# Causal attention written out for four batches in place of a loop over three and a last one

## The diff under test

The helper that repeats the body for the batches is a Python loop in place of an engine loop. The body is written into each of the five instruction streams four times, in place of twice (once in the loop, once behind it). All batch numbers are constants, so no wait and no address is computed from a register. The bodies themselves are unchanged, and the fourth is built with `last` true as before.

```diff
-        def batches(eng, body):
-
-            with eng.Fori(0, B - 1) as b:
-                body(b, False)
-            body(B - 1, True)
+        def batches(body):
+
+            for b in range(B):
+                body(b, b == B - 1)
...
-            batches(sp, body)
+            batches(body)
...
-            batches(pe, body)
+            batches(body)
```

More of the change, by code:

```diff
@@ L603, in body @@
                         combine(b * G + G - 1, (G - 1) % 2)
-            batches(dve, body)
+            batches(body)
             dve.wait_ge(s_sums, 16)
@@ L646, in body @@
                         act.activation(o_sb[:, c, :], o_ps[:, :], ACT.Copy).then_inc(s_o, 1)
-            batches(act, body)
+            batches(body)
         @block.gpsimd
@@ L703, in body @@
                             split_max(b * G + g + 1)
-            batches(pool, body)
+            batches(body)
 RING = 4
```

## The program it belongs to

```python
B, S, E = x.shape                       # 4, 1024, 128; 16 heads of 8
q, k, v = (shape_heads(y) for y in (x @ Wq.T, x @ Wk.T, x @ Wv.T))
q = q * cos + rotate_half(q) * sin
k = k * cos + rotate_half(k) * sin
scores = einsum('bhqd,bhkd->bhqk', q, k) * HEAD_DIM ** -0.5
scores = where(triu(ones((S, S)), k=1), -inf, scores)
out = einsum('bhqk,bhkd->bhqd', softmax(scores), v) @ Wo.T
```

## The kernel as it stood

| what | value |
|---|---|
| time, median of three runs | 1285.48 us |
| profiled execution | 1286.3 us, span 1284.6 us |
| TensorE matmul busy | 919.9 us, 72% |
| VectorE busy | 835.0 us, 65% |
| ScalarE busy | 659.4 us, 51% |
| scores (L491) | 721 matmuls in the trace, 232.2 us |
| score blocks for the maxima (L511) | 1152 matmuls, 221.1 us |
| values (L538) | 1536 matmuls, 166.5 us |
| row maxima (L586) | 576 reduces on VectorE, 362.1 us, from 93.7 us to 556.5 us |

### Profiler output for the unedited kernel

How to read it: one execution, slowest core, us unless ns; L and a number is a source line. 1 busy time by engine, 2 the same in 40 slices (tenths; PEclk the granted TensorE clock), 3 DMA queues, 4 the chain that set the end, 5 groups by cost and what they waited for, 6 DMA issues and landing times. The chain is left out here.

```text
span 1284.6 us, 22587 instructions
## 1 busy us (share of the span) xinstructions
PE 919.9 (72%) x5995; PEld 533.8 (42%) x6043; DVE 835.0 (65%) x2097; ACT 659.4 (51%) x1357; POOL 270.2 (21%) x347
## 2 busy tenths in 40 slices
PE   5548999899989999984242069913568999733990
PEld 3223344344434444421232059912326776622880
DVE  5649688678868788841784034429448999786127
ACT  2330777677757777775010034512268999621541
POOL 3450222222222222220243700054000000022001
PEclk9776899999989999998665579966788999956995
DMA  9433022112111111002702112211040000000002
GB/s 216 142 114 96 10 75 79 59 45 65 56 56 56 55 55 56 31 26 76 234 1 88 53 46 57 60 53 29 1 156 9 15 14 10 2 2 0 1 1 66
DMA packets 50790, 72.75 MB, mean 57 GB/s; under 512 B 7820, under 2 KB 36108, under 8 KB 47756
## 3 DMA queue, kind: packets, MB, share of 16 engines
q1 hardware_dynamic: 48652, 67.44, 17.2%
q0 software_dynamic: 2048, 4.20, 1.1%
HBM read 41.08 MB, written 24.38 MB: 51 GB/s over the span
## 5 line engine op out<-in xcount | busy, mean ns | idle before, releaser
L586 DVE TENSOR_REDUCE p_block_max<-p_sq 128x4 f32<-128x512 f32 x576 | 362.1, 684 | 97.2 <-PE p_sq L511 97.2
L620 ACT ACTIVATE p_probs<-p_st 128x512 f32<-128x512 f32 (+3 forms) x768 | 333.4, 500 | 118.6 <-PE p_st L491 107.1
L491 PE MATMUL p_st<-q_operands,k_operands 128*128 128x512 bf16 (+3 forms) x721 | 232.2, 329 | 17.1 <-ACT p_probs L620 8.9
L511 PE MATMUL p_sq<-k_operands,q_operands 96*128 96x128 bf16 (+3 forms) x1152 | 221.1, 285 | 6.7 <-DVE p_block_max L586 4.5
L538 PE MATMUL p_o_ps<-p_probs,v_with_ones 128*32 128x512 f32 (+3 forms) x1536 | 166.5, 506 | 0.6 <-ACT p_probs L620 0.6
L491 PEld LDWEIGHTS p_st<-q_operands,k_operands 128*128 128x128 bf16 x768 | 73.5, 97 | 176.1 <-ACT p_probs L620 141.1
L511 PEld LDWEIGHTS p_sq<-k_operands,q_operands 96*128 96x128 bf16 x1152 | 102.4, 101 | 72.2 <-DVE p_block_max L586 16.8
L681 POOL TENSOR_SCALAR_AFFINE_SELECT p_probs<-p_probs 128x512 f32<-128x512 f32 x128 | 81.2, 634 | 173.4 <-ACT p_probs L620 169.9
L1147 ACT ACTIVATE p_hT<-p_h_ps,ln_b 128x128 f32<-128x128 f32 x160 | 45.6, 368 | 109.7 <-PE p_h_ps L1107 109.2
L1440 PEld LDWEIGHTS p_y_ps<-VP,p_pT 128*128 128x128 f32 x512 | 62.6, 199 | 34.3 <-ACT p_pT L1484 28.6
L1440 PE MATMUL p_y_ps<-VP,p_pT 128*128 (+1 forms) x512 | 68.5, 289 | 11.3 <-DVE Y L1548 4.9
(11 more groups left out here) (204 smaller groups left out, 1440.4 us busy)
## 6 DMA issues: line engine op xcount, KB each, us to landing
q_operands<-q_parts SPq DMA_DIRECT2D x48, 192.0 KB
k_operands<-k_parts SPq DMA_DIRECT2D x48, 192.0 KB
heads_out<-p_o_sb SPq DMA_DIRECT2D x32, 256.0 KB, 2.3
w_all<-in_w SPq DMA_DIRECT2D x2, 2048.0 KB, 15.4
f_w<-in_f_w SPq DMA_DIRECT2D x2, 2048.0 KB, 9.9
q_parts<-p_split SPq DMA_DIRECT2D x4, 768.0 KB, 3.5
k_parts<-p_split SPq DMA_DIRECT2D x4, 768.0 KB, 3.5
sorted_in<-p_zeros SPq DMA_DIRECT2D x1, 2560.0 KB, 11.7
```

The source lines that it names most:

```text
L491: pe.matmul(st[(GH * s + h) % ST_RING][:, 0:w], K4[:, g, h, kb * P:(kb + 1) * P], Q4[:, g, h, q0:q0 + w], start=True, stop=True).then_inc( ...
L511: mm = pe.matmul(bank[:, at * P:(at + w) * P], Q4[0:96, g, h, qb * P:(qb + 1) * P], K4[0:96, g, h, kb * P:(kb + w) * P], start=(r == 0 and ...
L586: dve.tensor_reduce(slots[:, g % 2, u // len(MAX_BANKS), :, :, :].rearrange("p i k s -> p (i k s)")[:, slot:slot + 3 * step + 1:step], sq[ ...
L620: act.activation(PT[:, s % 3, h, 0:w], st[(GH * s + h) % ST_RING][:, 0:w], ACT.Exp, scale=SCALE).then_inc(s_exp, 1)
```

## A guess before measuring

TensorE was taken to set the pace in causal attention. Removing two jumps back at 6.7 us each takes off 13.4 us, with nothing else counted, giving 1272.0 us, range 1268.0 to 1276.5.

## Measured

The kernel now needs 1.4% less time.

| | before | after |
|---|---|---|
| median of six runs | 1285.51 us | 1267.62 us (1265.03 to 1268.56) |
| profiled execution, and its span | 1286.3, 1284.6 us | 1265.03, 1263.3 us |
| attention, first to last copy of o | 452.45 us | 438.07 us |
| mean granted clock | 0.853 | 0.856 |

The changed kernel takes 0.9859 of the time before (95% interval 0.9843 to 0.9874), 17.9 us less. The profiled execution after is the fastest of its six, so its span is 21.3 us shorter than before; the medians are the better guide.

A forecast was written before the change was run, and what follows sets the result against it.

The forecast's parts named there:

- Where the time would go: Causal attention, where the loop jumps back: TensorE idles 3.67 us and its clock drops to 0.79 over 16 us.
- straight code and constant waits: Causal attention's steady pace: neither moves it, as written-out batch four has 468 matmuls in 60 us against 471 looped.
- The price of a jump: Attention loop: 9.32 us across the jump against 2.64 at the exit, so 6.7 us each, 13.4 for two.
- the check by counting matmuls over 16 us: First jump: 74 TensorE matmuls where the steady pace would give 126; the missing 52 are 6.6 us.
- should only start earlier: Stages behind attention: they were to begin sooner, with no gain of their own counted.
- Whose pause it is: Jump back in attention: all 6.7 us lie on TensorE, thus on the path that sets the stage's end.
- The rival that straight code outruns the loading of instructions: Four attention bodies in a row: TensorE pauses cost 6.7 us each; four give about 1299 us; chance of slower 0.02.

## Looking back

### Why the prediction was right on the jumps and short in the size

**Main cause of the outcome.** The loop over three batches jumped back twice, and each time the instruction streams of TensorE and ScalarE stood still for 4 to 6 us. Written out, attention takes 438.1 us in place of 452.5, and 14.3 of those 14.4 us are the two places where the jumps stood: the copies of o on either side lay 16.40 and 15.91 us apart, now 9.01. With one of the two jumps put back, a hole of 7.0 us came back at its place and nowhere else. With each batch in a loop of a single pass, so that loops are entered but none jumps back, the kernel took 1268.45 us, as fast as the change (1267.62). That it is the jump, and not arithmetic with register values, shows in the records of the branch instructions, which the trace holds though the views of the profile leave them out. In the kernel before, TensorE's branch back is recorded as lasting 4.07 and 4.16 us, at the loop's exit 0.08 us; ScalarE's next instruction of any kind comes 4.9 and 5.9 us behind its branch, at the exit 0.07 us. The passes themselves ran no slower with register values: 104.64 us from the first to the last copy of a batch, against 104.75 us with constants.

**Where the time would go: right on the jumps.** The prediction put the gain in attention at the pause behind each jump and the lowered clock after it, and said that straight code and constant waits would not change the steady pace. The trace after has 127 matmuls at a clock of 1.00 in 16 us where there were 74 at 0.79, and 468 in 60 us of steady work, before 471.

**The price of a jump: 6.7 us predicted, 7.39 and 6.90 measured.** It was read by comparing the second jump with the loop's exit up to the next mask load. That point, 379.44 us, was too early, as the clock was still low there: TensorE's mean clock was 0.73 from 378 to 382 us and 1.00 only in the four microseconds behind. And the first jump was dearer than the second, which the check by counting matmuls over 16 us, 6.6 us, did not show. The two jumps gave 14.3 us and all of attention 14.4, so this term was 1.0 us short (14.4 for 13.4).

**That the stages outside attention "should only start earlier": wrong, and the larger miss.** It stands for a gain of zero there. The medians leave 3.5 us there: 17.9 less the 14.4 of attention. With it the kernel came to 1267.6 us, 0.4 us below the range. Two of the places can be seen, both in code that the change didn't touch. The matmuls of the mixture of experts, each row with its first and last start, first before, then after:

```profile
L1107 PE MATMUL p_h_ps<-p_xin,p_w_tile x320: 275/275/582, 749.7 to 837.0; 128*128 128x128 f32 x160
```

```profile
L1106 PE MATMUL p_h_ps<-p_xin,p_w_tile x320: 274/275/583, 732.5 to 818.4; 128*128 128x128 f32 x160
```

That is 87.3 us before and 85.9 after. The way from the routing's result to the first of these matmuls took 49.6 us before and 48.8 after. In the three kernels whose VectorE, GpSimd and SyncE streams kept the loop over three batches the stretch of matmuls took 87.3 to 87.4 us, with a single jump 86.8, and in the four where these streams were written out 85.8 to 86.5. All the time outside attention sorts the same way: 833 to 836 us in the first three, 829 to 832 us in the other five. That speaks for an effect of where in the streams the later code stands, but it was not isolated: most of these are single runs, the groups lie 1 to 7 us apart, and the start of the kernel alone varies by 2 us (first copy of o at 142.36 to 144.41 us) in no order that the form of the streams explains. Nor does the part behind attention sort so cleanly: 687.7 to 689.5 us in the first three, but 687.0 where TensorE's stream alone looped and 682.7 to 684.7 in the other three without a loop in these streams. What makes these 3.5 us stays open.

**Whose pause it is: told wrongly.** The prediction laid the 6.7 us on TensorE, whose 3.67 us of unexplained idle time is the plainest row. But with TensorE's stream written out and the other four in the loop, the kernel took 1288.16 us, nothing gained, and the holes were 7.5 and 8.2 us. With ScalarE's stream alone in the loop they were 7.6 and 6.8 us, with TensorE's alone 5.6 and 5.7. So the pauses run side by side and the one that ends last counts: ScalarE's, 5.1 us and another 1.6 us a moment later. In the trace before it stood in these two rows behind the second jump:

```profile
376.80 0.38 ACT L620 ACTIVATE p_probs<-p_st 128x256 f32<-128x256 f32 x1 [5.59 <-PE p_st L491]
...
378.73 1.30 ACT L620 ACTIVATE p_probs<-p_st 128x256 f32<-128x256 f32 x4 [1.55 <-issue]
```

ScalarE started 2.6 us after TensorE (374.21 us), and the view put its wait down to TensorE, though the scores had been ready for the last 2.2 us of it. Which pause is the longer is not fixed: with the one jump put back, TensorE stood still for 5.06 us itself and ScalarE followed 1.2 us later, for a hole of 7.0 us. The other three streams hardly paused: at both jumps of the kernel before, the next instruction of VectorE, GpSimd and SyncE came 0.2 to 0.3 us behind the branch. Their passes are also the shortest (306, 210 and 114 recorded instructions, against 470 of ScalarE and 1308 of TensorE, its matmuls not counted); that this is the reason was not tested. The sum for attention came out nearly right because it was read across the whole hole.

**The rival that straight code outruns the loading of instructions: did not happen.** In attention after, no distance between two copies of o is over 19.5 us, the steady one of a group's longer half, though the operand transfers are the same. The packets of instructions in the profile's two queues for them went down, 46 to 39 and 44 to 38, with more code to load, as they would if nothing is loaded twice going straight. With TensorE's stream alone in the loop they were 46 and 38, with ScalarE's alone 39 and 47. The Trainium skill, in "Runtime: NRT & Kernel Launch", section "Instruction fetch mechanics", says that instructions are fetched ahead in sequence only, and that a taken branch to a place outside the window held by the engine waits for a DMA fetch of the place. By that rule the streams stop at the jump and not at the exit, and the trace of TensorE and ScalarE agrees: 4.16 and 5.9 us at the branch of the second jump, 0.08 and 0.07 us at the loop's exit.

**What makes a jump so dear.** Three things add up. The streams stand still for about 3 us even with few transfers in flight: with the operands of each batch's last group not loaded, TensorE paused for 3.22 and 2.85 us, and ScalarE's next instruction came 2.6 and 2.5 us behind its branch. Operand loads in flight at that moment stretch ScalarE's restart past TensorE's: with them the two holes are 14.3 us, without them 8.0 us, in a single run. And the clock falls in the pause: in the kernel before, from 374 to 378 us, TensorE had 0.50 (1.2 GHz) and from 382 us on 1.00 (2.4 GHz). TensorE's busy time, matmuls, clock, DMA share and GB/s:

```profile
374.00:378.00 4.00, 2.86 (x14) 0.50 0.18 57
378.00:382.00 4.00, 4.00 (x32) 0.73 0.01 2
382.00:386.00 4.00, 3.94 (x36) 1.00 0.00 0
```

### What to carry to other kernels

An engine loop can have a price at each jump back, paid here by whichever of the long streams started last, and with TensorE at full clock it was more than TensorE's visible pause: 7 us for pauses of 3.6 to 5.1 us. Count the jumps, not the passes, and price one by comparing the same pair of milestones with and without a jump, far enough behind it that the clock is back. Writing out one stream only can bring nothing (1288.16 us with TensorE's alone). Where the body is too long to write out, it may help to place the end of a pass where no large transfers are in flight; one run speaks for it. And count the instructions of a variant before you trust what it is meant to keep: a loop of one pass kept no register value here.

### What was not expected of the hardware

- With operand transfers in flight (DMA share 0.61 in the 4 us of the first jump) ScalarE stood idle for 4.7 to 5.6 us at a jump and TensorE, where its stream jumped, for 3.6 to 5.1. In most kernels ScalarE's restart came in two steps, with one exponential between. Without the transfers its first step was no longer than TensorE's 3.2 us.
- At the same jumps VectorE, GpSimd and SyncE went on within 0.3 us of their branches.
- Four copies of a body load fewer packets of instructions than a loop over it: 39 and 38 against 46 and 44.
- Waits on a register's value cost nothing measurable in the steady pace: 104.64 us for a batch with them, 104.75 us with constants.
- Stages whose code was not touched changed by up to 1.6 us of 87 with the form of the code ahead of them.
